# GNN kernel, packing stage: the destination one-hots of two of six batches move to GpSimd, tile by tile

## Chip, core and metric

The kernel runs on one core of a Trainium2 chip. The metric is the device time of one execution in microseconds (us). An execution is timed on its own; a profile of one execution shows where the time goes. The engines are TensorE (PE: matmuls and transposes, with weight loads shown apart as PEld), VectorE (DVE), ScalarE (ACT), GpSimd (POOL) and SyncE (SP), which here only starts transfers.

## What is computed

The program is a stack of four graph layers over 12500 nodes with 48 features and 200000 edges, sorted by destination, each layer followed by a residual and a layer norm. The first layer, cut to what matters here, is ten hops of a weighted sum over edges:

```python
def step(f, _):
    msg = f[src] * edge_weight[:, None]
    agg = jax.ops.segment_sum(msg, dst, num_segments=n)
    f = (1.0 - ALPHA) * agg + ALPHA * feat_0
    return (f, None)
out, _ = jax.lax.scan(step, feat, None, length=K)
```

The kernel does a hop as matmuls with one-hot matrices: one picks the source rows, one adds weighted rows to their destinations. These one-hots are the same in each hop and in later layers. They are made once, in a packing stage, written to device memory (`gs`, "onehots" in the rows), and read back in each hop.

## The kernel before

The 98 blocks of 128 nodes are taken in 25 groups (`NGRP`). For each group `d`, `place_slots` has keys of 99 tiles of 128 slots: `lo_key` (source row within its block) and `dst_key` (destination row). A group's tiles are cut into six batches of 16 to 18 tiles (`NTILE = (18, 16, 16, 16, 16, 17)`). The packing loop (L1084 to L1161) makes two things for each batch `b`:

- the source one-hot. VectorE compares keys with a counter (`by_tile_inner`, L1074, one instruction for the whole batch, both inputs in SBUF). TensorE takes each tile twice: a matmul with ones that counts degrees (L1112) and a transpose into PSUM (L1117). ScalarE copies the transposed tiles to `packed` as fp8 (L1139).
- the destination one-hot. For batches 0 to 4 VectorE compares `dst_b` with a counter (`by_tile_outer`, L1078, one instruction for a batch, both inputs in SBUF). For the last batch (`ACT_B`) ScalarE makes it in two steps: the distance |counter - key| tile by tile (L1131, 17 instructions spread over the group, ahead of each batch's copies), then max(0, 1 - distance) over the whole batch (L1143). L1126 negates the keys first.

When both parts of a batch lie in `packed`, SyncE stores them to `gs` (L1158), in the order of the batches, so a batch that is late holds up the ones behind it. `packed` has one place for each batch: the semaphores `sent[b]` tell that batch `b` of the group before has landed, and who writes that place waits for it. The buffers between VectorE, TensorE and ScalarE are double: VectorE's source one-hot waits until the batch two before has been transposed (`turned_done`), TensorE waits until the copies of two before are done (`g_kept`). The instructions of each engine stand in the order of the code; no scheduler moves them. GpSimd has nothing to do in this loop.

Two other places of the trace are spoken of. In the counting stage (L477 to L598) VectorE makes one-hots of the same kind (L497, L506) and GpSimd has three instructions on one or two columns in each turn (L592, L595, L598). At the head of each hop (L1181 and on) VectorE splits the features (L1300, L1302, both inputs in SBUF) while GpSimd forms remainders (L1275) and copies a list of indices (L1281).

Of the kernel before, what the change touches and what calls it, by code (L numbers as in the profile page):

```python
# [9 lines left out]
P = 128  # L10
# [5 lines left out]
BF16 = mybir.dt.bfloat16  # L16
FP8 = mybir.dt.float8e4
I32 = mybir.dt.int32
ALU = mybir.AluOpType
ACT = mybir.ActivationFunctionType  # L20
# [13 lines left out]
def build(nc, x, src, dst, edge_attr, edge_weight, W1, b1, W2, b2, W3, b3, L2_W, L2_b,  # L34
# [31 lines left out]
    with ctx:  # L66
# [60 lines left out]
        def part(at, n, dt=F32):  # L127
            return arena[:, at:at + n] if dt == F32 else arena[:, at:at + n].bitcast(dt)
# [36 lines left out]
        def clear(sems, gathers=()):  # L165


            for s in gathers:
                nc.gpsimd.dma_reset(range(s.num, s.num + 1))
            if gathers:  # L170
                nc.all_engine_barrier()
            for s in [*sems, *gathers]:
                nc.sync.sem_clear(s)
            nc.all_engine_barrier()
# [710 lines left out]
        def place_slots():  # L885
# [12 lines left out]
            with nc.Block() as block:  # L898
                @block.scalar
                def _(act):  # L900
                    with act.Fori(0, NG // 2) as t:
                        for u in range(2):
                            g = t * 2 + u
                            act.wait_ge(summed, g + 1)
                            act.sem_inc(free_seen, 1)
                            nc.scalar.copy(value_now[:, u, :], slot_val[:, bass.ds(g, 1), HALF:TILES, :].rearrange("p a k v -> p (a k v)")).then_inc(value_picked, 1)  # L906
                            act.wait_ge(value_picked, g + 1)
                            act.sem_inc(free_seen, 1)
                            act.wait_ge(row_hot, g + 1)
                            act.sem_inc(free_seen, 1)  # L910
                            for j in range(2 * HALF):
                                k, v = HALF + j // 2, j % 2
                                m = nc.scalar.activation(values[u][:, k, v, :], by_row[u][:, :, k], ACT.Copy, scale=value_now[:, u, j:j + 1])  # L913
                            m.then_inc(valued_a, 1)
# [146 lines left out]
            hi_hot = part(28900 + 2 * P, NB // 2 + 1, BF16)[:, 0:NB]  # L1061
            deg_zero = local("degrees_zeroed")
            sent_seen, both_seen = (local(f"pack_{n}") for n in ("sent_seen", "both_seen"))
            ACT_B = NBATCH - 1
            ACT_TILES = slice(FIRST_TILE[ACT_B], FIRST_TILE[ACT_B] + NTILE[ACT_B])
            neg_key = part(28700, NTILE[ACT_B])
            far = part(23800, NTILE[ACT_B] * P // 2, BF16)
            negated, s_far, s_hot_a = (local(f"pack_{n}") for n in ("negated", "s_far", "s_hot_a"))

            def src_tiles(b):  # L1070
                return hot_src[b % 2][:, 0:NTILE[b] * P].rearrange("p (e t) -> p e t", t=NTILE[b])
# [9 lines left out]
            def s_part(b):  # L1081
                return packed[:, BATCH_AT[b] + G_COLS[b]:BATCH_AT[b] + BATCH_COLS[b]].bitcast(BF16)

            with nc.Block() as block:  # L1084
                @block.vector
                def _(dve):
                    nc.vector.memset(degrees, 0.0).then_inc(deg_zero, 1)
                    with dve.Fori(0, NGRP) as d:
                        for b in range(NBATCH):
                            at = bass.ds(d * NSB + FIRST_TILE[b], NTILE[b])  # L1090
                            dve.wait_ge(turned_done, d * NBATCH + (b + 1))
                            if NTILE[b] > NSRC[b]:
                                nc.vector.tensor_scalar(hi_hot, iota[:, 0:NB], hi_key[:, bass.ds(d, 1)], None, ALU.is_equal)
                            by_tile_inner(src_tiles(b), lo_b[:, at]).then_inc(src_hot, 1)
                            if b != ACT_B:
                                dve.wait_ge(sent[b], d * 16 + 16)
                                by_tile_outer(s_part(b), dst_b[:, at]).then_inc(s_hot, 1)
                    dve.wait_ge(turned_done, NGRP * NBATCH + 2)
                    nc.vector.tensor_copy(outdeg[:, :], degrees)

                @block.tensor
                def _(pe):
                    pe.sem_inc(turned_done, 2)
                    pe.sem_inc(g_kept, 2)
                    pe.wait_ge(deg_zero, 1)
                    with pe.Fori(0, NGRP) as d:
                        for b in range(NBATCH):
                            pe.wait_ge(src_hot, d * NBATCH + (b + 1))
                            pe.wait_ge(g_kept, d * NBATCH + (b + 1))
                            for i in range(NSRC[b]):  # L1110
                                s = FIRST_TILE[b] + i
                                nc.tensor.matmul(degrees[:, s:s + 1], src_tiles(b)[:, :, i], ones_b[:, 0:1], start=False, stop=True,  # L1112
                                                 skip_group_check=True)
                            if NTILE[b] > NSRC[b]:
                                nc.tensor.matmul(degrees, src_tiles(b)[:, :, NSRC[b]], hi_hot, start=False, stop=True, skip_group_check=True)
                            for i in range(NSRC[b]):
                                m = nc.tensor.transpose(turned[b % 2][:, i * P:(i + 1) * P], src_tiles(b)[:, :, i], ident_b[:, :])  # L1117
                            m.then_inc(turned_done, 1)

                @block.scalar  # L1120
                def _(act):
                    act.sem_inc(s_hot_a, 1)
                    with act.Fori(0, NGRP) as d:
                        act.wait_ge(s_hot_a, d + 1)
                        act.sem_inc(sent_seen, 1)
                        nc.scalar.activation(neg_key, dst_key[:, bass.ds(d * NSB + FIRST_TILE[ACT_B], NTILE[ACT_B])], ACT.Copy, scale=-1.0).then_inc(negated, 1)  # L1126
                        act.wait_ge(negated, d + 1)
                        act.sem_inc(sent_seen, 1)
                        for b in range(NBATCH):
                            for i in range(b * 3, min(b * 3 + 3, NTILE[ACT_B])):  # L1130
                                m = nc.scalar.activation(far[:, i * P:(i + 1) * P], iota_b[:, 0:P], ACT.Abs, bias=neg_key[:, i:i + 1])  # L1131
                            m.then_inc(s_far, 1)
                            act.wait_ge(turned_done, d * NBATCH + (b + 3))
                            act.wait_ge(sent[b], d * 16 + 16)
                            act.sem_inc(sent_seen, 1)
                            g_part = packed[:, BATCH_AT[b]:BATCH_AT[b] + G_COLS[b]].bitcast(FP8)
                            for i in range(0, NSRC[b], 8):
                                n = min(8, NSRC[b] - i)
                                m = nc.scalar.copy(g_part[:, i * P:(i + n) * P], turned[b % 2][:, i * P:(i + n) * P], saturate=True)  # L1139
                            m.then_inc(g_kept, 1)  # L1140
                        act.wait_ge(s_far, d * NBATCH + NBATCH)
                        act.sem_inc(sent_seen, 1)
                        nc.scalar.activation(s_part(ACT_B), far, ACT.Relu, bias=1.0, scale=-1.0).then_inc(s_hot_a, 1)  # L1143

                @block.sync
                def _(sp):
                    for b in range(NBATCH):
                        sp.sem_inc(sent[b], 16)
                    with sp.Fori(0, NGRP) as d:
                        for b in range(NBATCH):  # L1150
                            sp.wait_ge(g_kept, d * NBATCH + (b + 3))
                            sp.sem_inc(both_seen, 1)
                            if b == ACT_B:
                                sp.wait_ge(s_hot_a, d + 2)
                            else:
                                sp.wait_ge(s_hot, d * (NBATCH - 1) + (b + 1))
                            sp.sem_inc(both_seen, 1)
                            sp.dma_start(gs[bass.ds(d * P, P), BATCH_AT[b]:BATCH_AT[b] + BATCH_COLS[b]],  # L1158
                                         packed[:, BATCH_AT[b]:BATCH_AT[b] + BATCH_COLS[b]]).then_inc(sent[b], 16)
                    for b in range(NBATCH):  # L1160
                        sp.wait_ge(sent[b], 16 * NGRP + 16)  # L1161
            clear([negated, s_far, s_hot_a, deg_zero, sent_seen, both_seen, src_hot, turned_done, g_kept, s_hot, *sent])
            held.close()

        group_sums = sb("group_sums", [P, QB4 * 3 * D])
# [884 lines left out]
```

## Time and profile before

| what | value |
|---|---|
| median of 3 runs | 9461.76 us (9455.22 to 9463.97) |
| the profiled execution | 9461.09 us, span 9459.3 us |
| packing stage, 500 us from its middle | ScalarE 490.67, VectorE 442.51, TensorE 389.99, GpSimd 0.00 us busy |
| packing loop, first to last L1143 | 1321.6 to 1839.5 us, 25 times |
| granted TensorE clock in the stage | 0.50 of full speed, the 1.2 GHz level |
| whole span, busy shares | PE 84%, DVE 71%, ACT 46%, POOL 57% |

The span goes from the first to the last instruction. A view of the trace gives for each line, engine and operation how often it ran, how long one took, how long its engine had been idle before, and what ended that idle time ("<-"). Times of a timeline are us from the start of the span; the recorded length of an instruction includes the time in which it was started but could not proceed.

### The profile page before, as it was taken

What the parts mean: (1) busy time and instruction counts of PE and PEld (TensorE: products, weight loads), DVE (VectorE), ACT (ScalarE), POOL (GpSimd) and SP (SyncE); (2) the same over time, 40 slices, a digit from 0 to 9 for tenths busy, and PEclk for the clock granted to TensorE, in tenths of its full rate; (3) what the DMA queues carried; (4) which work ended last, traced back from release to release, by engine and by line L of the source; (5) the groups of instructions that cost most, each with busy time, mean ns of one, the idle gap of its engine ahead of it and who ended that gap; (6) DMA issues with size and microseconds to landing.
All of it is one profiled execution on the core that took longest, in us unless ns stands there. A gap on an engine that the chain in (4) does not pass through costs nothing. (4 is left out here: it accounts for less than half of the span.)

```text
span 9459.3 us, 551937 instructions
## 1 busy us (share of the span) xinstructions
PE 7902.7 (84%) x229013; PEld 6619.8 (70%) x229013; DVE 6696.4 (71%) x13250; ACT 4325.3 (46%) x9003; POOL 5404.2 (57%) x5427
## 2 busy tenths in 40 slices
PE   4857757798989899898989889589999999598595
PEld 4756657798989888898988889544544445387494
DVE  5679978887878778787878878644444444586487
ACT  1229969844444444444444444244444444343142
POOL 2530000076767677676767667477777777465074
PEclk6559965599999999999999999799899999798597
DMA  5210045598989889898989889633332323196195
GB/s 76 81 43 0 0 127 224 233 312 284 312 282 312 283 291 305 285 312 284 311 286 302 294 285 311 203 85 76 78 78 77 79 76 82 35 305 219 56 316 165
DMA packets 572217, 1835.96 MB, mean 194 GB/s; under 512 B 215007, under 2 KB 276471, under 8 KB 570239
## 3 DMA queue, kind: packets, MB, share of 16 engines
q1 hardware_dynamic: 492926, 1779.79, 56.6%
q0 software_dynamic: 59776, 46.03, 3.3%
q10 hardware_dynamic: 19328, 7.36, 0.4%
q8 instruction: 153, 2.51, 0.1%
q14 instruction: 34, 0.27, 0.0%
HBM read 1667.65 MB, written 160.19 MB: 193 GB/s over the span
## 5 line engine op out<-in xcount | busy, mean ns | idle before, releaser
L1275 POOL TENSOR_TENSOR arena<-arena 128x768 f32<-128x768 f32 (+2 forms) x1800 | 2740.5, 1523 | 2820.4 <-DVE arena L1331 2808.3
L1244 ACT CAST arena<-banks 128x384 bf16<-128x384 f32 (+1 forms) x3600 | 1991.5, 608 | 2739.6 <-DVE banks L1327 2739.6
L1363 PE MATMUL banks<-arena 128*128 128x48 bf16 x58800 | 2506.2, 184 | 12.8 <-issue 12.8
L1363 PEld LDWEIGHTS banks<-arena 128*128 128x128 fp8e4 x58800 | 2347.9, 96 | 62.8 <-issue 61.9
L1375 PE MATMUL banks<-arena 32*128 32x144 bf16 x118800 | 2286.1, 224 | 60.5 <-issue 44.0
L1331 DVE TENSOR_TENSOR arena<-banks,arena 128x384 f32<-128x384 f32 (+1 forms) x3600 | 1929.9, 567 | 557.7 <-ACT arena L1244 557.7
L1363 PE MATMUL banks<-xc,arena 128*128 128x48 bf16 x24500 | 2065.1, 185 | 279.1 <-issue 123.0
L1363 PEld LDWEIGHTS banks<-xc,arena 128*128 128x128 fp8e4 x24500 | 1907.6, 96 | 413.0 <-issue 161.8
L1327 DVE TENSOR_TENSOR banks<-banks,wslot 128x384 f32<-128x384 f32 (+1 forms) x3600 | 1879.3, 568 | 225.3 <-PE banks L1363 215.7
L1375 PEld LDWEIGHTS banks<-arena 32*128 32x128 bf16 x118800 | 1935.8, 92 | 144.7 <-issue 51.9
L1631 POOL DMA_INDIRECT f<-node_table,idx x1568 | 1564.6, 998 | 557.0 <-issue 465.6
L1729 DVE TENSOR_TENSOR arena<-banks,arena 128x384 f32<-128x384 f32 x196 | 109.3, 558 | 920.5 <-ACT arena L1650 920.5
L1788 PE MATMUL banks<-arena 128*48 128x512 f32 x784 | 448.8, 657 | 268.5 <-DMA f<-node_table,idx 268.5
L983 PE MATMUL banks<-arena 128*128 128x99 f32 x3136 | 397.1, 280 | 174.6 <-ACT arena L913 112.5
L1363 PE MATMUL banks<-f,arena 128*128 128x48 bf16 x4900 | 413.2, 184 | 134.4 <-DMA arena<-onehots 109.7
L913 ACT ACTIVATE arena<-arena 128x64 f32<-128x64 bf16 x1568 | 491.5, 397 | 52.9 <-ACT arena L906 40.8
L983 PEld LDWEIGHTS banks<-arena 128*128 128x128 f32 x3136 | 368.0, 193 | 203.6 <-DVE arena L943 105.9
L1363 PEld LDWEIGHTS banks<-f,arena 128*128 128x128 fp8e4 x4900 | 380.6, 96 | 175.5 <-issue 132.3
L1665 ACT COPY arena<-banks 128x512 f32<-128x512 f32 x392 | 229.9, 586 | 561.2 <-PE banks L1790 561.2
L1788 PEld LDWEIGHTS banks<-arena 128*48 128x48 f32 x784 | 67.4, 127 | 579.7 <-issue 338.1
L1284 POOL DMA_INDIRECT ov_rows<-node_table,idx_now x300 | 297.8, 993 | 238.7 <-POOL idx_now L1281 238.7
L1775 PE MATMUL banks<-arena,W_s 128*128 128x512 f32 x784 | 432.3, 634 | 0.0
(359 smaller groups left out, 10049.5 us busy)
## 6 DMA issues: line engine op xcount, KB each, us to landing
arena<-onehots SPq DMA_DIRECT2D x1200, 768.0 KB, 4.5
arena<-onehots SPq DMA_DIRECT2D x300, 864.0 KB, 4.7
arena<-onehots SPq DMA_DIRECT2D x300, 800.0 KB, 4.3
arena<-in_dst SPq DMA_DIRECT2D x195, 512.0 KB
onehots<-arena SPq DMA_DIRECT2D x100, 768.0 KB, 3.2
arena<-key_rows SPq DMA_DIRECT2D x196, 196.0 KB
node_table<-xc SPq DMA_DIRECT2D x11, 2352.0 KB, 17.6
f<-node_table,idx POOLq DMA_INDIRECT x1568
```

The costliest lines, as they stand in the source:

```text
L913: m = nc.scalar.activation(values[u][:, k, v, :], by_row[u][:, :, k], ACT.Copy, scale=value_now[:, u, j:j + 1])
L983: m = nc.tensor.matmul(banks[:, u, 0:NSB], values[u][:, k, :, :].rearrange("p v n -> p (v n)"), by_tile[u][:, k, :], start=k == 0, stop=k ...
L1244: m = nc.scalar.copy(as_bank(mp_b[:, b % 3, 0, tiles, :, 1]), bank)
L1275: nc.gpsimd.tensor_tensor(mp[:, b % 3, 2, 0:NTILE[b], :], mp[:, b % 3, 1, 0:NTILE[b], :], mp_b[:, b % 3, 1, 0:NTILE[b], :, 1], ALU.subtrac ...
L1284: pool.indirect_dma_start(out=ov_rows[:, i, :], out_offset=None, in_=table, in_offset=bass.IndirectOffsetOnAxis(ap=idx_now[:, i:i + 1], ax ...
L1327: nc.vector.tensor_tensor(bank, bank, w, ALU.mult).then_inc(m_done, 1)
L1331: m = nc.vector.tensor_tensor(as_bank(mp[:, r, 1, tiles, :]), bank, as_bank(mp_b[:, r, 0, tiles, :, 1]), ALU.subtract)
L1363: m = nc.tensor.matmul(to, hot[:, i * P:(i + 1) * P], x_part, start=c == 0, stop=c == 2)
L1375: m = nc.tensor.matmul(banks[:, 4 + q, 0:3 * D], hot[rows, i * P:(i + 1) * P], mp_b[rows, b % 3, :, i, :, 1], start=b == 0 and i == 0, sto ...
L1631: pool.indirect_dma_start(out=rows[:, u, k, 0:D], out_offset=None, in_=table, in_offset=bass.IndirectOffsetOnAxis(ap=idx[:, u, k:k + 1], a ...
L1775: nc.tensor.matmul(ps22[now], W2_s[:, :], h1T[:, now, :], start=True, stop=True).then_inc(lin2, 1)
L1788: nc.tensor.matmul(psT2[now][HC2:HC2 + D, :], xwin[:, u, :], hotT[:, now, :], start=True, stop=True, skip_group_check=True)
```

## The change

In the packing loop the destination one-hots of batches 2 and 5 (`POOL_B`) are now made by GpSimd. It copies the keys of its two batches to a fixed place (two copies, L1138 of the new file), waits for the place in `packed`, and compares a counter with one key per partition, tile by tile: 16 instructions for batch 2, 17 for batch 5, each of 128x128. VectorE keeps batches 0, 1, 3 and 4. ScalarE keeps only the copies of the transposed tiles. SyncE waits for GpSimd's semaphore in batches 2 and 5. Everything else is as before.

```diff
-            ACT_B = NBATCH - 1
+            POOL_B = (2, NBATCH - 1)
...
-                            if b != ACT_B:
+                            if b not in POOL_B:
                                 dve.wait_ge(sent[b], d * 16 + 16)
                                 by_tile_outer(s_part(b), dst_b[:, at]).then_inc(s_hot, 1)
...
-                        act.wait_ge(s_hot_a, d + 1)
-                        act.sem_inc(sent_seen, 1)
-                        nc.scalar.activation(neg_key, dst_key[:, bass.ds(d * NSB + FIRST_TILE[ACT_B], NTILE[ACT_B])], ACT.Copy, scale=-1.0).then_inc(negated, 1)
...
-                            for i in range(b * 3, min(b * 3 + 3, NTILE[ACT_B])):
-                                m = nc.scalar.activation(far[:, i * P:(i + 1) * P], iota_b[:, 0:P], ACT.Abs, bias=neg_key[:, i:i + 1])
-                            m.then_inc(s_far, 1)
...
-                        nc.scalar.activation(s_part(ACT_B), far, ACT.Relu, bias=1.0, scale=-1.0).then_inc(s_hot_a, 1)
+                @block.gpsimd
+                def _(pool):
+                    pool.sem_inc(s_hot_p, len(POOL_B))
+                    with pool.Fori(0, NGRP) as d:
+                        pool.wait_ge(s_hot_p, d * len(POOL_B) + len(POOL_B))
+                        pool.sem_inc(pool_seen, 1)
+                        for i, b in enumerate(POOL_B):
+                            nc.gpsimd.tensor_copy(pool_key[i], dst_key[:, bass.ds(d * NSB + FIRST_TILE[b], NTILE[b])]).then_inc(key_picked, 1)
+                        for i, b in enumerate(POOL_B):
+                            pool.wait_ge(key_picked, d * len(POOL_B) + (i + 1))
+                            pool.sem_inc(pool_seen, 1)
+                            pool.wait_ge(sent[b], d * 16 + 16)
+                            pool.sem_inc(pool_seen, 1)
+                            for k in range(NTILE[b]):
+                                m = nc.gpsimd.tensor_scalar(s_part(b)[:, k * P:(k + 1) * P], iota_b[:, 0:P], pool_key[i][:, k:k + 1], None, ALU.is_equal)
+                            m.then_inc(s_hot_p, 1)
...
-                            if b == ACT_B:
-                                sp.wait_ge(s_hot_a, d + 2)
+                            if b in POOL_B:
+                                sp.wait_ge(s_hot_p, d * len(POOL_B) + (POOL_B.index(b) + 1 + len(POOL_B)))
```

On ScalarE the head of a turn of the loop stood so before (L1126 to L1139; "arena" is the SBUF area that holds `packed` and the keys, "banks" is PSUM):

```order
L1126 ACT_TABLE_LOAD
L1126 ACTIVATE arena<-arena 128x17
L1131 ACTIVATE arena<-iota_b,arena 128x128 x3
L1133 ISA
L1134 ISA
L1139 ACT_TABLE_LOAD
L1139 ACTIVATE arena<-banks 128x1024 x2
L1139 ACTIVATE arena<-banks 128x256
L1131 ACTIVATE arena<-iota_b,arena 128x128 x3
```

and stands so now, where L1128 is the copy that was L1139:

```order
L1120 ISA
L1123 ISA
L1128 ACT_TABLE_LOAD
L1128 ACTIVATE arena<-banks 128x1024 x2
L1128 ACTIVATE arena<-banks 128x256
L1122 REGISTER_ALU
L1128 ACTIVATE arena<-banks 128x1024 x2
```

The distances ahead of the copies are gone, and one of the two table loads of a turn with them.

On VectorE batches 2 and 3 of a turn began so before, a source one-hot (L1074), a destination one-hot (L1078), and the next source one-hot:

```order
L1074 TENSOR_TENSOR arena<-arena 128x2048
L1078 ISA
L1078 TENSOR_TENSOR arena<-iota_b,arena 128x2048
L1091 REGISTER_ALU
L1074 ISA
L1074 TENSOR_TENSOR arena<-arena 128x2048
```

and begin so now (L1072 and L1076 are the same two lines):

```order
L1072 TENSOR_TENSOR arena<-arena 128x2048
L1089 REGISTER_ALU
L1072 ISA
L1072 TENSOR_TENSOR arena<-arena 128x2048
L1076 ISA
L1076 TENSOR_TENSOR arena<-iota_b,arena 128x2048
```

Two source one-hots now follow one another where the destination one-hot of batch 2 stood. On GpSimd, which had no row in this place, a turn of the loop is now, with the semaphores that a row waits for:

```order
L1138 ISA [waits pack_s_hot_p]
L1138 COPY arena<-arena 128x16
L1138 ISA
L1138 COPY arena<-arena 128x17
L1140 REGISTER_ALU
L1142 ISA [waits pack_key_picked]
L1145 ISA [waits pack_sent2]
L1145 TENSOR_SCALAR arena<-iota_b,arena 128x128 x16
L1145 TENSOR_SCALAR arena<-iota_b,arena 128x128 [waits pack_key_picked,pack_sent5]
L1145 TENSOR_SCALAR arena<-iota_b,arena 128x128 x16
```

All 33 compares of a turn are GpSimd's, and both batches wait for their places in `packed`.

## Rows read from the trace of the kernel before

**Rows 1.** One line's instructions, L1143: count, ns min/median/max, first and last start

```profile
L1143 ACT ACTIVATE arena<-arena x25: 2017/2021/2022, 1321.6 to 1839.5; 128x2176 bf16<-128x2176 bf16 x25
```

**Rows 2.** Busy time by stretch (us): span, us, engines, clock, DMA share, GB/s

```profile
1320.00:1820.00 500.00, 389.99 (x4579) 381.73 (x4578) 442.51 (x279) 490.67 (x785) 0.00 (x0) 0.50 0.55 224
```

**Rows 3.** Waits from 1320 to 1820 us: us in total, times, longest

```profile
PE banks L1112 <- ACT arena L1139: 110.0, 23, 4.8
```

**Rows 4.** Groups by line, 1320 to 1820 us: count, busy us, mean ns, idle before

```profile
L1139 ACT ACTIVATE arena<-banks 128x1024 fp8e4<-128x1024 bf16 x278 | 271.1, 1038 | 2.5 <-PE banks L1117 1.2
L1078 DVE TENSOR_TENSOR arena<-iota_b,arena 128x2048 bf16<-128x2048 bf16 x93 | 212.3, 2283 | 0.0
L1131 ACT ACTIVATE arena<-iota_b,arena 128x128 bf16<-128x128 bf16 x391 | 132.2, 421 | 2.8
L1074 DVE TENSOR_TENSOR arena<-arena 128x2048 bf16<-128x2048 bf16 x93 | 119.9, 1289 | 47.7 <-PE banks L1117 47.7
L1143 ACT ACTIVATE arena<-arena 128x2176 bf16<-128x2176 bf16 x24 | 48.5, 2021 | 0.0
L1126 ACT ACT_TABLE_LOAD x23 | 29.5, 1283 | 4.5 <-ACT arena L1143 4.5
```

**Rows 5.** Timeline of the packing loop, VectorE: start us, us, line, operation

```profile
1559.26 2.29 DVE L1078 TENSOR_TENSOR arena<-iota_b,arena 128x2048 bf16<-128x2048 bf16 x1
...
1561.46 1.22 DVE L1074 TENSOR_TENSOR arena<-arena 128x2048 bf16<-128x2048 bf16 x1
```

**Rows 6.** Groups by line and shape on GpSimd, whole span

```profile
L1265 POOL TENSOR_TENSOR arena<-arena,group_sums 128x192 f32 x624 | 370.8, 594 | 0.0
...
L598 POOL TENSOR_TENSOR arena<-arena 98x2 f32 x196 | 39.3, 200 | 36.6 <-POOL arena L595 36.6
...
L225 POOL IOTA iota_i<- 128x256 int32 x1 | 0.3, 343 | 0.4 <-POOLq L2041 0.4
L226 POOL IOTA row_i<- 128x1 int32 x1 | 0.1, 124 | 0.0
```

**Rows 7.** Two lines of GpSimd in the counting stage: ns min/median/max, first and last

```profile
L592 POOL CAST arena<-arena x196: 188/870/1221, 121.5 to 607.9; 98x1 bf16 x196
L595 POOL TENSOR_TENSOR arena<-arena x196: 186/189/1043, 123.3 to 608.2; 98x1 bf16<-98x1 f32 x196
```

**Rows 8.** Timeline of a hop, GpSimd: two instructions in a row

```profile
1896.77 1.47 POOL L1275 TENSOR_TENSOR arena<-arena 128x768 f32<-128x768 f32 x1 [1.18 <-DVE arena L1331]
1898.19 0.59 POOL L1265 TENSOR_TENSOR arena<-f,group_sums 128x192 f32 x1
```

**Rows 9.** Timeline of the counting stage, VectorE and GpSimd

```profile
380.12 0.68 DVE L506 TENSOR_TENSOR arena<-arena 98x1024 bf16<-98x1024 bf16 x1
380.31 1.04 POOL L595 TENSOR_TENSOR arena<-arena 98x1 bf16<-98x1 f32 x1
...
380.72 0.56 DVE L497 TENSOR_TENSOR arena<-arena 128x784 bf16<-128x784 bf16 x1
```

**Rows 10.** Timeline of the head of a hop, VectorE and GpSimd

```profile
1870.17 0.85 DVE L1300 TENSOR_TENSOR arena<-xc 128x672 f32<-128x672 f32 x1
1870.34 2.01 POOL L1275 TENSOR_TENSOR arena<-arena 128x768 f32<-128x768 f32 x1 [2.95 <-DVE arena L1331]
1871.06 2.00 DVE L1302 TENSOR_TENSOR arena<-arena 128x672 bf16<-128x672 f32 x1
1872.30 0.81 POOL L1281 COPY idx_now<-idx_ov 128x1 int32<-128x1 int32 x1
```

**Rows 11.** Two lines of VectorE: ns min/median/max, first and last start

```profile
L1302 DVE TENSOR_TENSOR arena<-arena x84: 857/2002/2166, 1851.9 to 8967.5; 128x672 bf16<-128x672 f32 x84
...
L506 DVE TENSOR_TENSOR arena<-arena x196: 681/683/691, 124.9 to 607.4; 98x1024 bf16<-98x1024 bf16 x196
```

More of the change, by code:

```diff
@@ L1063, in place_slots @@
             sent_seen, both_seen = (local(f"pack_{n}") for n in ("sent_seen", "both_seen"))
-            ACT_B = NBATCH - 1
[L1065 to L1068, printed above, removed]
+            POOL_B = (2, NBATCH - 1)
+            s_hot_p, pool_seen, key_picked = (local(f"pack_{n}") for n in ("s_hot_p", "pool_seen", "key_picked"))
+            pool_key = [part(28700 + i * max(NTILE), max(NTILE))[:, 0:NTILE[b]] for i, b in enumerate(POOL_B)]
             def src_tiles(b):
@@ L1121, in _ @@
                 def _(act):
-                    act.sem_inc(s_hot_a, 1)
                     with act.Fori(0, NGRP) as d:
-                        act.wait_ge(s_hot_a, d + 1)
-                        act.sem_inc(sent_seen, 1)
-                        nc.scalar.activation(neg_key, dst_key[:, bass.ds(d * NSB + FIRST_TILE[ACT_B], NTILE[ACT_B])], ACT.Copy, scale=-1.0).then_inc(negated, 1)
-                        act.wait_ge(negated, d + 1)
-                        act.sem_inc(sent_seen, 1)
                         for b in range(NBATCH):
-                            for i in range(b * 3, min(b * 3 + 3, NTILE[ACT_B])):
-                                m = nc.scalar.activation(far[:, i * P:(i + 1) * P], iota_b[:, 0:P], ACT.Abs, bias=neg_key[:, i:i + 1])
-                            m.then_inc(s_far, 1)
                             act.wait_ge(turned_done, d * NBATCH + (b + 3))
@@ L1140, in _ @@
                             m.then_inc(g_kept, 1)
-                        act.wait_ge(s_far, d * NBATCH + NBATCH)
-                        act.sem_inc(sent_seen, 1)
-                        nc.scalar.activation(s_part(ACT_B), far, ACT.Relu, bias=1.0, scale=-1.0).then_inc(s_hot_a, 1)
+                @block.gpsimd
[14 more added lines that the diff above has]
+                            m.then_inc(s_hot_p, 1)
                 @block.sync
@@ L1152, in _ @@
                             sp.sem_inc(both_seen, 1)
-                            if b == ACT_B:
-                                sp.wait_ge(s_hot_a, d + 2)
+                            if b in POOL_B:
+                                sp.wait_ge(s_hot_p, d * len(POOL_B) + (POOL_B.index(b) + 1 + len(POOL_B)))
                             else:
-                                sp.wait_ge(s_hot, d * (NBATCH - 1) + (b + 1))
+                                sp.wait_ge(s_hot, d * (NBATCH - len(POOL_B)) + (b + 1 - sum(i < b for i in POOL_B)))
                             sp.sem_inc(both_seen, 1)
@@ L1161, in _ @@
                         sp.wait_ge(sent[b], 16 * NGRP + 16)
-            clear([negated, s_far, s_hot_a, deg_zero, sent_seen, both_seen, src_hot, turned_done, g_kept, s_hot, *sent])
+            clear([s_hot_p, pool_seen, key_picked, deg_zero, sent_seen, both_seen, src_hot, turned_done, g_kept, s_hot, *sent])
             held.close()
```

## Prediction, made before the changed kernel had run

> **What bounds the kernel now.** The change touches one stage alone, the packing loop of `place_slots`, so I read the trace of that stage and leave the rest of the span as it is. The line that ends each turn of the loop (L1143) ran 25 times, first at 1321.6 us and last at 1839.5 us [rows 1]; the distance over 24 turns is 517.9 / 24 = 21.58 us for one group. The stage is thus about 25 x 21.58 = 540 us, 5.7% of the span, and this bounds what a change here can do.
>
> The busy time of each engine in 500 us from the middle of the stage comes next [rows 2]. ScalarE is busy for 490.67 of them (98%), VectorE for 442.51, TensorE's matmuls for 389.99, GpSimd for nothing. The reader is to see that ScalarE sets the pace and that GpSimd is free. The waits say the same: the longest in that stretch is TensorE's degree matmuls waiting for ScalarE's copies, 110.0 us in 23 turns [rows 3], about 4.8 us in each turn, which is the stretch in which ScalarE does its last and first work of a group and copies nothing.
>
> The groups by line show what ScalarE does [rows 4]. In 500 us, or 23.2 turns, it spends 271 us on the large copies (L1139), 132 us on the distances (L1131), 48.5 us on the pass that turns distances into one-hots (L1143), and 29.5 us on the table load ahead of L1126.
>
> **What the change takes away.** ScalarE loses L1126 with its table load, L1131 and L1143. Their rows add up to 132.2 + 48.5 + 29.5 = 210 us, 9.1 us of a turn [rows 4]. Of its 490.67 / 23.2 = 21.1 us some 12 us stay, the copies and one table load, so ScalarE falls well below the others and bounds nothing.
>
> VectorE loses the destination one-hot of batch 2, one instruction of 2.283 us [rows 4]. Successive VectorE instructions overlap slightly: L1078 began at 1559.26 and the next, L1074, at 1561.46, so one costs 2.20 us of VectorE's time [rows 5]. VectorE now has 442.51 / 500 x 21.58 = 19.1 us of work in a turn, and 16.9 us afterwards. TensorE has 389.99 / 500 x 21.58 = 16.8 us and keeps it.
>
> If nothing else came in, the turn would fall to about 17.4 us (16.9 and the handovers), which is worth 25 x 4.2 = 105 us.
>
> **What the change adds.** GpSimd gets two small copies of keys and 33 compares of 128x128 per turn. No row of this trace shows a GpSimd compare of that size, so I bound it. From below: GpSimd's iota, which reads nothing from SBUF, took 343 ns on 256 columns and 124 ns on one [rows 6], so 128 columns by that line are 124 + 127 x 0.86 = 233 ns. From above: its two-input add took 200 ns on 2 columns and 594 ns on 192 [rows 6], 2.07 ns a column, so 128 columns are 200 + 126 x 2.07 = 461 ns; a compare with a constant per partition streams one input instead of two. The compare is nearer to neither, so I take the middle, 0.35 us. The two key copies are like the smallest GpSimd instructions, 0.19 us each [rows 7]. In one turn that is 33 x 0.35 + 2 x 0.19 = 11.9 us. Two small effects are left to cancel: of successive GpSimd instructions one starts some 0.05 us before the last has ended (1896.77 + 1.47 against 1898.19 [rows 8]), which gives back 1.6 us over 33, and the three waits of GpSimd in a turn and the handovers to VectorE cost about as much.
>
> Alone, 11.9 us on an idle engine would be hidden under VectorE's 16.9 us. The trace speaks against that. In the counting stage GpSimd has two-input instructions on a single column (L595). Most took 189 ns, but the longest took 1043 ns [rows 7]. One such case began at 380.31 while VectorE's L506 ran (380.12 for 0.68) and ended at 381.35, just as L497, which VectorE had begun at 380.72 without a break, was over at 381.28 [rows 9]. So GpSimd waited not only for the VectorE instruction that was running but for the one right behind it as well. L506 and L497 are `tensor_tensor` with both inputs in SBUF and a broadcast operand; L497 is the same form as the source one-hot L1074. The hop loop shows the other direction [rows 10]: VectorE's L1302 began at 1871.06 while GpSimd's L1275 (1870.34 for 2.01, to 1872.35) was at work, and took 2.00 us, though its shortest is 857 ns [rows 11]. The missing 1.14 us end with GpSimd. The next GpSimd copy at 1872.30 then took 0.81 us, until L1302 was done at 1873.06. Both directions are an exclusion for the length of an instruction.
>
> The Trainium skill states this as a rule, in "SBUF — State Buffer", Who interferes with whom: a VectorE instruction with two SBUF inputs and a GpSimd instruction that reads SBUF share a read interface, and whichever comes first keeps it while the other fully blocks. The rows above agree with it (1043 against 189 ns, 2.00 against 0.857 us). By that rule the change puts two engines in a row; without it GpSimd's work would be hidden.
>
> In the packing loop both remaining VectorE lines (L1074 and L1078) are `tensor_tensor` with both inputs in SBUF, and they are nearly all of VectorE's work. So the two engines' times add: 16.9 + 11.9 = 28.8 us a turn, 7.2 us more than now, and 25 x 7.2 = +180 us.
>
> **Where it shows on the path.** VectorE works back to back, as far ahead as its waits allow, and GpSimd gets little in between, by the case at 380.31. SyncE's queue takes the six batches in order. Its store of batch 2 waits for GpSimd, and the stores of batches 3, 4, 5 are queued behind it. When VectorE comes to the next group's batch 3 it needs that store (`sent[3]`) and stops; then GpSimd works off its 16 tiles alone. The landing of the store is covered, as GpSimd goes on with batch 5 meanwhile. At batch 5 the same happens again with the store of batch 0 behind it. ScalarE's copies wait on the same stores, TensorE on the copies. All this is inside the sum, since one of VectorE and GpSimd works at any time. The first and last turn can add some us, and nothing behind the stage's barrier changes.
>
> The profiled execution took 9461.09 us, 0.7 us below the median of 9461.76, so no correction is due: 9461 + 180 = 9641 us.
>
> One sentence goes by a page instead of rows: the Trainium skill, "GPSIMD Engine Reference", Elementwise — side-by-side cycle accounting, gives about 1.8 cycles at 1.2 GHz for an element of a tight loop, so 128 columns are an estimated 192 ns, with 190 ns of fixed cost 0.38 us, and the sum would be 9666 us; no run here shows it.
>
> **The rivals.** (1) No exclusion here. The waits in the counting stage and the hop loop could have another reason, or the compare with a per-partition constant may not ask for the same port. Then GpSimd's 11.9 us lie beside VectorE's work, and the loop turns at 17.4 us: 9461 - 105 = 9356 us. For it speaks that in the counting stage VectorE's L506 never lengthened (681 to 691 ns over 196 [rows 11]), though GpSimd's small instructions fell into the same time; against it, that GpSimd's did, and that VectorE's L1302 lengthened as well once GpSimd's instruction was a long one. It decides from the point where GpSimd's and VectorE's busy times overlap by more than about 7 us a turn. 0.13.
>
> (2) Exclusion, but short tiles. If 33 compares in a row stream so that each adds only its 128 columns (0.86 ns each, 0.11 us), GpSimd needs 33 x 0.11 + 0.38 = 4 us, some of which falls in pauses that VectorE has anyway: 16.9 + 4 = 20.9 to 21.6 us, so 9444 to 9462 us, no change. Back-to-back GpSimd rows overlap by 0.05 us only [rows 8], which speaks against it. 0.05.
>
> (3) Exclusion and slow tiles. A compare that writes 1 or 0 may be slower than an add. At 0.6 us a tile GpSimd needs 20.2 us, the turn is 37.1 us, and the time 9461 + 25 x 15.5 = 9849 us. 0.10.
>
> The forecast, exclusion with a tile between the bounds, has the remaining 0.72.
>
> **How the numbers follow.** The lower bound of 0.233 us, less 0.05 us of overlap, gives 33 x 0.18 + 0.4 = 6.4 us, a turn of 23.3 us and +43 us, 9504 us. The upper bound of 0.461 us gives 15.6 us, a turn of 32.5 us, with 1 us of handovers 33.5 us: +298 us, 9759 us. I reach a little into rival 3 and take 9504 to 9785. Outside lie rival 1, part of rival 2 and most of rival 3, about two in ten. The measurement can tell about 0.2% (19 us) from no change: faster has 0.13 (rival 1), the same 0.05 (rival 2), slower 0.82 (forecast and rival 3).
>
> **What would show it.** In the changed kernel's busy times by stretch, VectorE and GpSimd should add up to about the length of the stretch, TensorE and ScalarE should both be well under it. The mean of the 128x128 compare should read about 0.35 us where VectorE is still and some should read 1.2 to 4 us, where they waited behind VectorE. VectorE's L1074 and L1078 should show longest times above the 1.5 and 2.55 us of now. The turn, from first to last of a line that runs 25 times, should be 28.8 us. A turn of about 17.4 us with GpSimd and VectorE busy at once would be rival 1; busy times that don't add to the stretch, with ScalarE or SyncE waiting for landings instead, would mean that my order of waits is wrong.

## The result and the profile after

The changed kernel takes 9761.75 us (median of 8, 9755.81 to 9766.48) against 9464.12 us before (median of 8): a ratio of 1.0313, interval 1.0301 to 1.0324. It is slower by 298 us. The forecast was slower, at 9641 us in a range of 9504 to 9785 us.

The first view to take again is the one that gave the length of a turn. The small VectorE compare with the high keys (L1091, L1093 of the file before) runs once a turn:

```profile
L1091 DVE TENSOR_SCALAR arena<-iota,arena x25: 294/375/379, 1314.1 to 2127.3; 128x98 bf16<-128x98 f32 x25
```

A turn is (2127.3 - 1314.1) / 24 = 33.88 us, after 21.58 us before [rows 1]. The difference, 12.3 us over 25 turns, is 307 us, the measured loss of 298 us to within 10 us. Busy time by stretch (columns as in [rows 2]: span, length, TensorE matmuls, weight loads, VectorE, ScalarE, GpSimd, clock, DMA share, GB/s):

```profile
1330.00:2100.00 770.00, 392.49 (x4439) 370.23 (x4438) 388.75 (x248) 295.19 (x314) 756.96 (x792) 0.50 0.35 142
```

ScalarE went from 98% busy to 38%, as the change means to. TensorE is at 51% and VectorE at 50%. GpSimd, which did nothing, is busy 98% of the stretch. The groups and waits of 500 us tell what with (groups: count, busy us, mean ns, idle before and its cause):

```profile
L1145 POOL TENSOR_SCALAR arena<-iota_b,arena 128x128 bf16<-128x128 bf16 x487 | 487.0, 1020 | 4.6 <-POOL arena L1138 4.6
...
L1128 ACT ACTIVATE arena<-banks 128x1024 fp8e4<-128x1024 bf16 x175 | 169.2, 1021 | 309.7 <-DMA onehots<-arena 190.3 <-PE banks L1115 119.2
...
L1076 DVE TENSOR_TENSOR arena<-iota_b,arena 128x2048 bf16<-128x2048 bf16 x44 | 102.9, 2340 | 126.9 <-DMA onehots<-arena 126.9
```

```profile
DVE arena L1076 <- DMA onehots<-arena: 246.6, 29, 10.5
...
ACT arena L1128 <- DMA onehots<-arena: 190.3, 30, 7.3
```

A compare takes 1.02 us in the mean. VectorE, which before waited for TensorE, now stops twice a turn (29 times in 14.8 turns) for 8.5 us, for the landing of a batch behind one of GpSimd's. A turn is VectorE's 17.1 us of work (388.75 / 770 x 33.88) and two such stops, 2 x 8.4 us.

The spread of single instructions shows what a compare's 1.02 us is (ns min/median/max, first and last start):

```profile
L1145 POOL TENSOR_SCALAR arena<-iota_b,arena x825: 591/600/4016, 1302.9 to 2151.0; 128x128 bf16<-128x128 bf16 x165
...
L1072 DVE TENSOR_TENSOR arena<-arena x150: 1211/1346/1523, 1298.9 to 2127.5; 128x2048 bf16<-128x2048 bf16 x100, 128x2304 bf16<-128x2304 bf16 x25, 128x2176 bf16<-128x2176 bf16 x25
...
L1076 DVE TENSOR_TENSOR arena<-iota_b,arena x100: 2277/2376/2559, 1300.2 to 2125.1; 128x2048 bf16<-128x2048 bf16 x75, 128x2304 bf16<-128x2304 bf16 x25
```

Most compares take 600 ns, some up to 4016 ns, so a mean of 1.02 us holds 0.42 us of waiting, 33 x 0.42 = 13.9 us a turn. VectorE's longest instructions are as short as before; only the medians of L1076 and of the small compare L1091 rose, from 2284 to 2376 and from 267 to 375 ns. One case in the timeline shows who gives way (start us, us, line, operation; the first fence is GpSimd's, the second VectorE's):

```profile
1609.84 3.72 POOL L1145 TENSOR_SCALAR arena<-iota_b,arena 128x128 bf16<-128x128 bf16 x1
```

```profile
1609.62 2.29 DVE L1076 TENSOR_TENSOR arena<-iota_b,arena 128x2048 bf16<-128x2048 bf16 x1 [8.30 <-DMA onehots<-arena]
1611.83 1.35 DVE L1072 TENSOR_TENSOR arena<-arena 128x2048 bf16<-128x2048 bf16 x1
1613.09 2.38 DVE L1076 TENSOR_TENSOR arena<-iota_b,arena 128x2048 bf16<-128x2048 bf16 x1
```

VectorE comes back from its stop at 1609.62. The compare that GpSimd begins at 1609.84 lasts until 1613.56, that is through L1076 and L1072 to 1613.18 and then 0.38 us more. This is the pattern of [rows 9], a single GpSimd instruction that waits through two of VectorE's. Those last 0.38 us run beside the next L1076, which is lengthened by 0.09 us only.

When VectorE stands still, eight compares in a row started within 4.0 us:

```profile
L1145 POOL TENSOR_SCALAR arena<-iota_b,arena x8: 598/600/601, 1603.5 to 1607.5; 128x128 bf16<-128x128 bf16 x8
```

The single starts of this stop run from 1601.765 to 1609.839 us, 14 distances in 8.074 us: 0.577 us from one compare to the next.

### The profile page after: what moved, and what is told of

Same layout as the page of the kernel before. It is cut to its first block and busy times, and to the rows that moved or that the text cites. A ratio compares the mean times of both kernels' runs of the same rounds, so it can differ in the third digit from the quotient of the medians.

```text
span 9761.8 us, 552488 instructions
## 1 busy us (share of the span) xinstructions
PE 7905.2 (81%) x229013; PEld 6612.0 (68%) x229013; DVE 6650.2 (68%) x13225; ACT 4124.5 (42%) x8503; POOL 6235.0 (64%) x6302
## 5 line engine op out<-in xcount | busy, mean ns | idle before, releaser
L1145 POOL TENSOR_SCALAR arena<-iota_b,arena 128x128 bf16<-128x128 bf16 x825 | 827.2, 1023 | 7.4 <-POOL arena L1138 7.3
L1110 PE MATMUL banks<-ones_b,arena 128*128 128x1 bf16 x2450 | 174.0, 201 | 458.9 <-DVE arena L1072 457.7
L1076 DVE TENSOR_TENSOR arena<-iota_b,arena 128x2304 bf16<-128x2304 bf16 (+1 forms) x100 | 239.4, 2394 | 398.4 <-DMA onehots<-arena 398.4
L1128 ACT ACTIVATE arena<-banks 128x1024 fp8e4<-128x1024 bf16 (+1 forms) x325 | 296.6, 973 | 499.3 <-DMA onehots<-arena 302.5
```

Source lines behind the costliest of these rows:

```text
L1145: m = nc.gpsimd.tensor_scalar(s_part(b)[:, k * P:(k + 1) * P], iota_b[:, 0:P], pool_key[i][:, k:k + 1], None, ALU.is_equal)
```

## The experiments

Theory: in each turn GpSimd's compares and VectorE's work add, since a VectorE instruction with two inputs in SBUF and a GpSimd instruction that reads SBUF exclude each other. Rival: nothing excludes; SyncE's order of stores, with waits for GpSimd's batches and landings, makes the turn long. Lengths of a turn below are worked out from the line of the high keys, as above.

**One tile per batch.** What does the removal from ScalarE and VectorE bring by itself? (The batches are cleared once ahead of the loop.)

```diff
-                            for k in range(NTILE[b]):
+                            for k in range(1):
                                 m = nc.gpsimd.tensor_scalar(s_part(b)[:, k * P:(k + 1) * P], iota_b[:, 0:P], pool_key[i][:, k:k + 1], None, ALU.is_equal)
```

> GpSimd makes one tile instead of 16 or 17 in each of its two batches; the other 31 tiles of a turn are left out (their one-hots stay zero). Theory of the sum (VectorE's work plus GpSimd's tiles in each turn): GpSimd keeps about 2 us of a turn, so the turn falls from 33.9 to about 17.4 us (VectorE 16.9, TensorE 16.8) and the time to about 9355 us, 105 us under the kernel before. Rival, the order of stores (SyncE waits for GpSimd's batch, later batches queue behind it, and the landings of 4.4 us are what costs): the handovers stay as they are, so the turn stays above 25 us and the time above 9540 us.

Measured: 9364.59 us, ratio 0.9896 (0.9867 to 0.9925). From the lines of this kernel:

```profile
L1093 DVE TENSOR_SCALAR arena<-iota,arena x25: 261/265/271, 1316.3 to 1746.7; 128x98 bf16<-128x98 f32 x25
...
L1148 POOL TENSOR_SCALAR arena<-iota_b,arena x50: 1877/3716/3954, 1305.1 to 1739.5; 128x128 bf16<-128x128 bf16 x50
```

The turn is 17.93 us with the same stores, waits and landings. The order of stores costs little as long as GpSimd is early (17.4 us were forecast without it), and the removal is worth 99 us. Even so each of the two lone compares of a turn took 1.9 to 4.0 us, since VectorE now works nearly without a stop: 3.7 us for 0.6 us of work.

**The counter of the destination one-hots in PSUM.** One of the two inputs of L1076 leaves SBUF; order, sizes and waits within a turn stay. The counter in PSUM is f32, where the one in SBUF is bf16.

```diff
+            iota_p = banks[:, 7, 0:P]
...
-                return nc.vector.tensor_tensor(to.rearrange("p (t e) -> p t e", e=P), iota_b[:, 0:P].unsqueeze(1).broadcast_to(shape),
+                return nc.vector.tensor_tensor(to.rearrange("p (t e) -> p t e", e=P), iota_p.unsqueeze(1).broadcast_to(shape),
                                                keys.unsqueeze(2).broadcast_to(shape), ALU.is_equal)
...
+                    nc.vector.tensor_copy(iota_p, iota[:, 0:P]).then_inc(deg_zero, 1)
...
```

> VectorE's destination one-hots (4 of its 10 large instructions, about 9.2 us of a turn) read the counter from PSUM instead of SBUF, so they have one SBUF input; everything else is as in the changed kernel. Theory, exclusion by the second SBUF input: GpSimd waits only for the source one-hots (about 7.9 us) and the turn falls from 33.9 to about 26.3 us, the time to about 9570 us. Rival, order of stores or slow GpSimd instructions without exclusion: no change, 9762 us.

Measured: 9565.64 us, ratio 1.0109 (1.0079 to 1.0138).

```profile
L1149 POOL TENSOR_SCALAR arena<-iota_b,arena x825: 590/597/2962, 1298.9 to 1949.4; 128x128 bf16<-128x128 bf16 x165
...
L1095 DVE TENSOR_SCALAR arena<-iota,arena x25: 261/264/570, 1313.5 to 1929.5; 128x98 bf16<-128x98 f32 x25
...
L1078 DVE TENSOR_TENSOR arena<-banks,arena x100: 2275/2285/2559, 1299.8 to 1927.3; 128x2048 bf16<-128x2048 f32 x75, 128x2304 bf16<-128x2304 f32 x25
```

The turn is 25.67 us, 8.2 us less, for the price of an operand that lies elsewhere. L1078 takes 2285 ns, so VectorE has not become faster; it only no longer stands in GpSimd's way in these instructions. Single compares of this trace show it side by side: one that began at 1612.62 us, while L1078 ran (1610.67 to 1612.96), took 0.60 us; the next, begun at 1613.19 while the source one-hot L1074 ran (1612.88 to 1614.09), took 1.37 us. L1074 reads a counter of its own, `count_rep`, and not GpSimd's `iota_b`, so it is not a counter read by both engines that makes GpSimd wait.

**All counters in PSUM, and the same form with the counters in SBUF.** The pair makes VectorE nearly equally slow in both and differs in the memory of one input, and with it in that input's type (f32 in PSUM, bf16 in SBUF). The edit below comes on top of the one before.

```diff
-                return nc.vector.tensor_tensor(to, count_rep[:, :, 0:to.shape[2]], keys.unsqueeze(1).broadcast_to(to.shape), ALU.is_equal)
+                return nc.vector.tensor_tensor(to, iota_p.unsqueeze(2).broadcast_to(to.shape), keys.unsqueeze(1).broadcast_to(to.shape), ALU.is_equal)
```

The control has `iota_b[:, 0:P]` for `iota_p`, and its destination one-hots are those of the changed kernel.

> As the run before, and the source one-hots too read the counter from PSUM, broadcast over the tiles, which takes away their fast mode (about 2.2 instead of 1.3 us each, VectorE 22 to 23 us a turn). Theory, exclusion: none is left, the two engines run side by side, the turn is the longer of VectorE (23) and GpSimd (19.6), about 23.3 us, the time about 9497 us; GpSimd's tiles are all near 0.6 us. Rival without exclusion: VectorE's 6 us more do not matter or add up, the time is 9762 us or more.

> Control to the run with all counters in PSUM: the source one-hots read the same broadcast counter, but from SBUF, and the destination one-hots stay as they were; VectorE again has 22 to 23 us a turn. Theory, exclusion: GpSimd's 19.6 us plus about 18 to 20 us of waiting, a turn of 38 to 40 us, 9870 to 9910 us. Rival without exclusion: the same time as with the counters in PSUM.

Measured: 9489.42 us in PSUM, ratio 1.0025 (1.0013 to 1.0036), and 9920.25 us in SBUF, ratio 1.0483 (1.0453 to 1.0514). The compares, the source one-hots and the line of the high keys with the counters in PSUM:

```profile
L1149 POOL TENSOR_SCALAR arena<-iota_b,arena x825: 590/601/615, 1298.6 to 1864.4; 128x128 bf16<-128x128 bf16 x165
...
L1095 DVE TENSOR_SCALAR arena<-iota,arena x25: 251/253/260, 1318.6 to 1866.4; 128x98 bf16<-128x98 f32 x25
...
L1074 DVE TENSOR_TENSOR arena<-banks,arena x150: 2268/2271/2558, 1298.3 to 1866.6; 128x2048 bf16<-128x2048 f32 x100, 128x2304 bf16<-128x2304 f32 x25, 128x2176 bf16<-128x2176 f32 x25
```

and in SBUF:

```profile
L1145 POOL TENSOR_SCALAR arena<-iota_b,arena x825: 590/600/5039, 1304.1 to 2305.7; 128x128 bf16<-128x128 bf16 x165
...
L1091 DVE TENSOR_SCALAR arena<-iota,arena x25: 294/376/378, 1319.6 to 2280.9; 128x98 bf16<-128x98 f32 x25
...
L1072 DVE TENSOR_TENSOR arena<-iota_b,arena x150: 2276/2371/2559, 1299.0 to 2281.2; 128x2048 bf16<-128x2048 bf16 x100, 128x2304 bf16<-128x2304 bf16 x25, 128x2176 bf16<-128x2176 bf16 x25
```

The turn is 22.83 against 40.05 us, 431 us of the total, for the place of one operand. In PSUM not one of 825 compares took longer than 615 ns while VectorE was busy without a break:

```profile
1350.00:1700.00 350.00, 266.43 (x3014) 251.20 (x3014) 350.00 (x169) 203.27 (x216) 297.07 (x535) 0.50 0.52 213
```

In SBUF the longest took 5039 ns. This settles the exclusion. The type does not explain it: in [rows 10] VectorE's L1302 reads f32 from SBUF and met the same exclusion. The Trainium skill has both halves in "SBUF — State Buffer", Who interferes with whom: a VectorE instruction with two SBUF inputs contends with a GpSimd instruction that reads SBUF, one with at most one, outside VectorE's two-port modes, does not. 615 and 5039 ns agree.

**Half the columns.** What does a compare cost by itself? (The batches are cleared once ahead of the loop, as above.)

```diff
-                                m = nc.gpsimd.tensor_scalar(s_part(b)[:, k * P:(k + 1) * P], iota_b[:, 0:P], pool_key[i][:, k:k + 1], None, ALU.is_equal)
+                                m = nc.gpsimd.tensor_scalar(s_part(b)[:, k * P:k * P + P // 2], iota_b[:, 0:P // 2], pool_key[i][:, k:k + 1], None, ALU.is_equal)
```

> GpSimd's 33 compares of a turn make 64 of 128 columns each; the other half of these one-hots is left out (zero). What is disputed is the price of a tile, forecast at 0.35 us and found at 0.58 us from start to start. If the columns cost (fixed 0.19 us and about 3 ns a column), a tile takes 0.38 us, the turn falls by 33 x 0.19 = 6.3 us to 27.6 us, the time to about 9605 us. If the cost is fixed per instruction (a constant per partition to fetch, code to start), a tile still takes over 0.53 us and the time stays above 9720 us.

Measured: 9642.80 us, ratio 1.0197 (1.0177 to 1.0218).

```profile
L1148 POOL TENSOR_SCALAR arena<-iota_b,arena x825: 432/447/3806, 1303.2 to 2034.9; 128x64 bf16<-128x64 bf16 x165
...
L1093 DVE TENSOR_SCALAR arena<-iota,arena x25: 321/322/325, 1314.3 to 2019.0; 128x98 bf16<-128x98 f32 x25
```

64 columns are worth 600 - 447 = 153 ns, 2.4 ns a column, so 128 columns are 306 ns and the fixed part is 294 ns. Neither expectation was met in full: the columns cost less than 3 ns, the fixed part more than 190 ns. The turn fell by 4.5 us to 29.36 us, near 33 x 0.153 = 5.0 us.

**Batch 5 alone on GpSimd.** One part of the change without the other; VectorE keeps batch 2.

```diff
-            POOL_B = (2, NBATCH - 1)
+            POOL_B = (NBATCH - 1,)
```

> The change without its part on batch 2: GpSimd makes the destination one-hots of batch 5 only, VectorE those of batches 0 to 4 as before the change. Theory, exclusion: GpSimd's 17 x 0.58 + 0.5 = 10.3 us plus about 0.81 of VectorE's 19.1 us, a turn of 25.8 us, about 9560 us, still slower than before. Rival without exclusion: the turn is VectorE's 19.1 us and handovers, 19.6 us, about 9415 us, faster than before.

Measured: 9642.69 us, ratio 1.0197 (1.0180 to 1.0214). The sign is the theory's, the size is not: 80 us more. The idle times tell why, first GpSimd's before L1145, then VectorE's before L1076 (us in total, times):

```profile
  DMA onehots<-arena: 81.3, 24
...
  DMA onehots<-arena: 235.6, 23
```

With one batch GpSimd waits 3.4 us a turn for the landing of its own place. One turn in the timeline, GpSimd's rows and then VectorE's:

```profile
1602.29 6.95 POOL L1145 TENSOR_SCALAR arena<-iota_b,arena 128x128 bf16<-128x128 bf16 x8
1609.50 0.20 POOL L1138 COPY arena<-arena 128x17 f32 x1 [0.26 <-POOL arena L1145]
1613.09 6.22 POOL L1145 TENSOR_SCALAR arena<-iota_b,arena 128x128 bf16<-128x128 bf16 x5 [3.39 <-DMA onehots<-arena]
```

```profile
1603.33 1.48 DVE L1072 TENSOR_TENSOR arena<-arena 128x2304 bf16<-128x2304 bf16 x1
1615.10 2.56 DVE L1076 TENSOR_TENSOR arena<-iota_b,arena 128x2304 bf16<-128x2304 bf16 x1 [10.29 <-DMA onehots<-arena]
```

VectorE stands still for 10.3 us. In this time GpSimd makes 11 of its 17 compares, 11 x 0.577 = 6.3 us, and waits 3.4 us for the landing of the store it has just made possible; in these 3.4 us neither engine works. In the changed kernel the compares of the other batch fill such a landing. The other six compares of a turn wait under VectorE's instructions. VectorE's 19.3 us and the stop make about the turn of 29.29 us (first and last L1091 at 1315.5 and 2018.5 us). The expectation of 25.8 us had no term for the landing: 25.8 + 3.4 = 29.2 us, and 25 x 3.4 = 85 us is what was missing. So the order of stores, the rival, does have a part here: it costs time once GpSimd's batch is late and nothing else is left to do.

**Batch 5 alone, and the counter of the destination one-hots in PSUM.** The two edits above together.

> GpSimd makes batch 5 only, and VectorE's destination one-hots read the counter from PSUM. Theory, exclusion: it is left only for the source one-hots (7.9 us); GpSimd's 10.3 + 6.4 = 16.7 us lie under VectorE's 19.1 us, the turn is about 19.6 us and the time about 9415 us, 50 us faster than the kernel before. If the destination one-hots cost VectorE more with the counter in PSUM, by 0.3 us each, the turn is 21.1 us and the gain about 12 us. Rival, order of stores: no faster than the run with batch 5 on GpSimd and the counter in SBUF.

Measured: 9392.96 us, ratio 0.9934 (0.9918 to 0.9951), faster than the kernel before by some 65 us. Busy time by stretch:

```profile
1350.00:1700.00 350.00, 312.10 (x3608) 301.20 (x3607) 350.00 (x221) 239.96 (x257) 277.77 (x331) 0.50 0.62 254
```

VectorE is busy all the time and sets the pace, 19.10 us a turn (L1095 from 1315.2 to 1773.6 us). The only difference to the run with batch 5 and the counter in SBUF is one operand, and it is worth 250 us: the waiting, and with it the landing that GpSimd's lateness laid bare.

**The kernel before without the negation.** Not a test of the theory but a try at a cheaper relief of ScalarE: copy the keys, and put the sign into the scale of the distances.

```diff
-                        nc.scalar.activation(neg_key, dst_key[:, bass.ds(d * NSB + FIRST_TILE[ACT_B], NTILE[ACT_B])], ACT.Copy, scale=-1.0).then_inc(negated, 1)
+                        nc.scalar.copy(neg_key, dst_key[:, bass.ds(d * NSB + FIRST_TILE[ACT_B], NTILE[ACT_B])]).then_inc(negated, 1)
...
-                                m = nc.scalar.activation(far[:, i * P:(i + 1) * P], iota_b[:, 0:P], ACT.Abs, bias=neg_key[:, i:i + 1])
+                                m = nc.scalar.activation(far[:, i * P:(i + 1) * P], iota_b[:, 0:P], ACT.Abs, bias=neg_key[:, i:i + 1], scale=-1.0)
```

> The kernel before the change with one edit on ScalarE: the keys are copied instead of negated, and the sign goes into the scale of the distances. If the copy shares its function table with the copies of the transposed tiles, one of the two table loads of a turn (1.28 us each) goes; ScalarE is the bound at 21.6 us a turn, so the turn falls to 20.3 us and the time to about 9432 us. If both loads stay, no change, 9464 us.

Measured: 9459.47 us, ratio 1.0002 (0.9992 to 1.0011), no change. Both loads stayed:

```profile
L1126 ACT ACT_TABLE_LOAD x24 | 30.8, 1283 | 4.7 <-ACT arena L1143 4.7
L1139 ACT ACT_TABLE_LOAD x23 | 29.5, 1283 | 0.4
```

Distances stand between the copy of the keys and the copies behind it, but that alone does not explain the second load: in the rest of the turn distances and copies alternate without one. Why both loads stay is open.

## Why the prediction came out as it did

The direction and the exclusion were right, the size was too small: +180 us forecast, +298 us measured. The step that failed is the price of a compare.

- **What the change takes away.** Forecast 105 us with a turn of 17.4 us. With the compares nearly gone the turn was 17.93 us and the gain 99 us. Right.
- **The exclusion.** Read from [rows 9, 10] and shown by the pair with the counters in PSUM and SBUF, 431 us apart. Right, and the rival without it falls: with nothing excluded the changed kernel's work fits in 22.83 us even with VectorE slowed down.
- **The price of a compare.** This step failed. The forecast took 0.35 us as the middle between the iota line (233 ns) and the two-input add (461 ns), and held that a compare with a constant streams one input and so lies below the add. It measured 0.60 us, 0.577 from start to start: the fixed part is 294 ns, where the iota had 124 ns on one column and the add 200 ns on two, and a column is 2.4 ns, more than the add's 2.07. So the upper bound of 0.461 us was no bound. Mis-sized by 33 x (0.577 - 0.35) = 7.5 us a turn, 187 us.
- **The two engines' times add.** Not quite. VectorE's 17.1 us, 33 x 0.577 = 19.0 us and two key copies with their waits, 0.9 us, add up to 37.0 us, but the turn is 33.9: some 3.1 us a turn are hidden. Six of a turn's 33 compares take over 0.7 us, 2.96 us in the mean. They wait under VectorE's instructions, get in where one ends, and run on beside the next (the case at 1613.18), so their 6 x 0.577 = 3.5 us cost VectorE little. Against 28.8 us the turn has 7.5 us more from the price and 0.7 us from VectorE's work and the copies, less the 3.1 us: 25 x 5.1 = 127 us, and 180 + 127 = 307 us, the 12.3 us a turn found above.
- **Luck in the range.** The working for its upper end, a tile of 0.461 us and 1 us of handovers, comes to the measured +298 us. This is luck: the tile cost more than that, and the hidden part made up for it.
- **Rival 3, slow tiles.** Its tile of 0.6 us is the one that was found; its time of 9849 us was too high mainly for the part that is hidden, 25 x 3.1 = 78 us. It had been given 0.10, against 0.72 for a tile between the bounds, and the result lies between the two.
- **Where it shows.** VectorE was to stop at batch 3 and at batch 0 behind GpSimd's stores: two stops a turn of 8.4 us, right, and with both batches GpSimd covers the landings. ScalarE and TensorE well under the stretch: 38% and 51%, right. Compares of 1.2 to 4 us among short ones: up to 4016 ns, right. That the short ones would take 0.35 us was wrong: 0.60. That VectorE's longest times would rise was wrong: 1523 and 2559 ns, against 1501 and 2554 before. GpSimd does nearly all of the waiting.

## What to carry to other kernels

An idle GpSimd is no free helper for a VectorE whose instructions read two operands from SBUF: before moving work there, look in the trace for GpSimd instructions whose longest time is several times their shortest and see which VectorE instructions they lie under. If VectorE's form allows it without loss, put one small operand, here a counter, into PSUM; with batch 5 on GpSimd that turned a loss of 2% into a gain of 0.7% for the same split of work. The source one-hot did lose by it as it was tried here, with a broadcast counter: 1.35 us became 2.27 us, and 2.37 us with that counter in SBUF, so the broadcast and not the memory was the cost. And price a small GpSimd instruction by its own kind, or by a range that goes above the nearest row, not by the kind next to it.

## What the runs showed that was not expected

- The exclusion is lopsided. A compare waits for whole VectorE instructions (up to 5.0 us), while VectorE was lengthened by about 0.09 us at a time (2376 and 2371 against 2284 and 2271 ns in the median). The Trainium skill, "SBUF — State Buffer", Summary: rules for kernel authors, says of such a pair that the second one to issue fully blocks until the first finishes. For a long GpSimd add [rows 10] this nearly held: L1302 was over 0.71 us after it and takes 0.857 us at its shortest, so it got in some 0.15 us before the add's recorded end. For a 128-column compare it did not, and the measurement decides. That GpSimd needs the interface only while it reads would fit both, but was not tried by itself.
- VectorE's compare of 2048 columns for the destination one-hots costs the same with one operand in PSUM: 2285 against 2284 ns.
- GpSimd's compare of 64 and 128 columns took 447 and 600 ns, 2.4 ns a column. The estimate of 0.38 us that the prediction made by "GPSIMD Engine Reference" of the Trainium skill was too low by 0.2 us.
